# Eight-core attention and mixture-of-experts layer: later casts, attention heads inside tiles, and a wide first norm in place

## The edit

The nine cast blocks go out in four parts of 4, 1, 2 and 2; the last part stands behind the first three loads of the ring. Attention heads are issued at places listed in `HEAD_AT`: entry (n, 0) is in the middle of TensorE's tile n, (n, 1) behind it. The residual rows of x are asked for after 28 query tiles alone; the wait for all 32 stands at the second half. The sum of y takes two tiles in one operation, the sum of squares is one tile behind, and the norm works in place on 2 tiles (first half) or 4 tiles (second half) by one operation each for mean and scale. The second half's statistics come after 8 of 16 steps of the first down tiles, and ScalarE runs one small Gelu ahead of the down projection.

```diff
-CAST_PARTS = [CAST[0:4], CAST[4:6], CAST[6:9]]
+CAST_PARTS = [CAST[0:4], CAST[4:5], CAST[5:7], CAST[7:9]]
+HEAD_AT = {(16 + f, 0): f - 3 for f in range(3, 15)}
+HEAD_AT |= {(30, 1): 12, (31, 0): 13, (31, 1): 14}
+HEAD_AT |= {(32 + oc, 1): oc - 2 for oc in range(2, 14)}
+HEAD_AT |= {(46, 0): 12, (46, 1): 13, (47, 0): 14, (47, 1): 15}
...
+    def ys(th, oc, n):
+        return rA[:, th * 8192 + oc * 512:th * 8192 + (oc + n) * 512]
+    def over(a, n):
+        return a.unsqueeze(1).to_broadcast((128, n, 512))
+    def x2_of(th, oc):
+        return 8 + oc // 4 + 1 if th else oc // 2 + 1
...
                        jc == 0, jc == 15)
+                if jc == 7 and (n, 0) in HEAD_AT:
+                    attn_head(0, HEAD_AT[n, 0])
...
+            if n == 16:
+                den_mm(0, 14)
+                den_mm(0, 15)
             if f >= 2:
                 den_mm(th, f - 2)
-            if th == 1 and f >= 1:
-                attn_head(0, f - 1)
-            if n == 15:
-                den_mm(0, 14)
-                den_mm(0, 15)
-        attn_head(0, 15)
-        den_mm(1, 14)
-        den_mm(1, 15)
+            if (n, 1) in HEAD_AT:
+                attn_head(0, HEAD_AT[n, 1])
...
+                if n == 0 and fc == 4:
+                    attn_head(0, 15)
+                elif n == 0 and fc == 8:
+                    den_mm(1, 14)
+                elif fc == 7 and (32 + n, 0) in HEAD_AT:
+                    attn_head(1, HEAD_AT[32 + n, 0])
             t.then_inc(s_w, 1)
-            if th == 0:
-                attn_head(1, oc)
-            elif oc == 0:
+            if n == 0:
+                den_mm(1, 15)
+            elif n == 16:
                 ln_stats(0)
+            elif (32 + n, 1) in HEAD_AT:
+                attn_head(1, HEAD_AT[32 + n, 1])
...
-        down3(0, 13)
+        down3(0, 8)
         ln_stats(1)
-        down3(13, 16)
+        down3(8, 16)
...
+        act(e, pre[:], epsc[:], AF.Gelu)
...
         def ln1(i):
-            th, oc = i // 16, i % 16
+            th, n = (0, 2) if i < 8 else (1, 4)
+            oc = n * (i - 8 * th)
...
-            tt(e, tmp[oc % 2], y1(th, oc), mean, ALU.subtract).then_inc(s_l1, 1)
+            y = ys(th, oc, n).rearrange("p (o c) -> p o c", c=512)
+            tt(e, y, y, over(mean, n), ALU.subtract).then_inc(s_l1, 1)
             e.wait_ge(s_l1, i + 1)
-            tt(e, y1(th, oc), tmp[oc % 2], rstd, ALU.mult).then_inc(s_x2, 1)
+            tt(e, y, y, over(rstd, n), ALU.mult).then_inc(s_x2, 1)
+
+        def sum2(th, oc):
+            e.wait_ge(s_sqr, 16 * th + oc + 1)
+            if oc == 1:
+                tt(e, S2[th], sqt[0], sqt[1], ALU.add).then_inc(s_s2, 1)
+            else:
+                e.wait_ge(s_s2, 15 * th + oc - 1)
+                tt(e, S2[th], S2[th], sqt[oc % 2], ALU.add).then_inc(s_s2, 1)
...
-        ring(RING[0:6])
+        ring(RING[0:3])
+        cast(CAST_PARTS[3])
+        ring(RING[3:6])
...
             if n == 0:
                 e.wait_ge(s_q, 28)
+            elif n == 16:
                 e.wait_ge(s_sq, 32)
```

More of the change, by code:

```diff
@@ L296, in build_nc @@
           [msl(1024 + i * 512) for i in range(4)]]
-    S1 = [rA[:, 14336:14848], msl(4096)]
-    S2 = [rA[:, 14848:15360], msl(4608)]
+    S1 = [rA[:, 14336:15360], msl(4096, 1024)]
+    S2 = [rA[:, 15360:15872], msl(5120)]
     sqt = [msl(3072), msl(3584)]
     mean, rstd = msl(0), msl(512)
-    tmp = [msl(5120), msl(5632)]
+    pre = sb("pre", (128, 1), F32)
     def y1(th, oc):
         return rA[:, th * 8192 + oc * 512:th * 8192 + oc * 512 + 512]
+    def ys(th, oc, n):
[4 more added lines that the diff above has]
+        return 8 + oc // 4 + 1 if th else oc // 2 + 1
     def x2b(th, oc):
@@ L669, in ln_stats @@
                 e.wait_ge(s_ln, 3)
-            e.wait_ge(s_s1, 15 * th + 15)
+            e.wait_ge(s_s1, 8 * th + 8)
             e.wait_ge(s_s2, 15 * th + 15)
-            mm(e, bank[6][:], matf, S1[th], True, True).then_inc(s_st, 1)
+            mm(e, bank[6][:], matf, S1[th][:, 0:512], True, True).then_inc(s_st, 1)
             mm(e, bank[7][:], matf, S2[th], True, True).then_inc(s_st, 1)
@@ L726, in router @@
             for jc in range(16):
-                e.wait_ge(s_x2, 16 * th + jc + 1)
+                e.wait_ge(s_x2, x2_of(th, jc))
                 q = 32 * (jc % 4)
@@ L981, in scalar @@
             i = n % 2
+            if (n, 0) in HEAD_AT:
+                head(HEAD_AT[n, 0])
             e.wait_ge(s_q, n + 1)
@@ L990, in scalar @@
             act(e, t3[i], t2[i], AF.Exp).then_inc(s_qx, 1)
-            if th == 1 and f >= 1:
-                head(f - 1)
+            if (n, 1) in HEAD_AT:
+                head(HEAD_AT[n, 1])
         head(15)
@@ L1000, in x2_copy @@
             th, oc = i // 16, i % 16
-            e.wait_ge(s_x2, i + 1)
+            e.wait_ge(s_x2, x2_of(th, oc))
             if oc == 0:
@@ L1010, in scalar @@
             th, oc = n // 16, n % 16
+            if (32 + n, 0) in HEAD_AT:
+                head(16 + HEAD_AT[32 + n, 0])
             e.wait_ge(s_y, n + 1)
@@ L1020, in scalar @@
             if th == 0:
-                head(16 + oc)
+                if (32 + n, 1) in HEAD_AT:
+                    head(16 + HEAD_AT[32 + n, 1])
             elif oc == 0:
                 ln_sqrt(0)
-            else:
-                x2_copy(oc - 1)
+            elif oc % 2 and oc > 1:
+                x2_copy(oc - 3)
+                x2_copy(oc - 2)
+        x2_copy(14)
         x2_copy(15)
         ln_sqrt(1)
+        act(e, pre[:], epsc[:], AF.Gelu)
         def down_gelu(d):
@@ L1040, in grow_copy @@
                 e.wait_ge(s_lgm, 2)
-                e.wait_ge(s_x2, 32)
+                e.wait_ge(s_x2, 12)
             act(e, grow(ti), bankh[GROW_BANK[ti]][:], AF.Copy).then_inc(s_gra, 1)
@@ L1227, in vector @@
             tt(e, sq(th, f), t1[i], t3[i], ALU.add).then_inc(s_sq, 1)
-            if th == 1 and f >= 1:
-                head(f - 1)
-            if n == 15:
+            if (n, 1) in HEAD_AT:
+                head(HEAD_AT[n, 1])
+            if n == 16:
                 rden(0)
         head(15)
-        rden(1)
         def ln_stat(th):
@@ L1239, in ln_stat @@
                 e.wait_ge(s_at, 32)
+            else:
+                e.wait_ge(s_x2, 8)
             e.tensor_copy(mean, bank[6][:]).then_inc(s_ln, 1)
@@ L1249, in ln1 @@
         def ln1(i):
-            th, oc = i // 16, i % 16
+            th, n = (0, 2) if i < 8 else (1, 4)
+            oc = n * (i - 8 * th)
             if oc == 0:
                 e.wait_ge(s_ln, 4 * th + 4)
-            if i >= 2:
-                e.wait_ge(s_x2, i - 1)
-            tt(e, tmp[oc % 2], y1(th, oc), mean, ALU.subtract).then_inc(s_l1, 1)
+            y = ys(th, oc, n).rearrange("p (o c) -> p o c", c=512)
+            tt(e, y, y, over(mean, n), ALU.subtract).then_inc(s_l1, 1)
             e.wait_ge(s_l1, i + 1)
-            tt(e, y1(th, oc), tmp[oc % 2], rstd, ALU.mult).then_inc(s_x2, 1)
+            tt(e, y, y, over(rstd, n), ALU.mult).then_inc(s_x2, 1)
[3 more added lines that the diff above has]
+                tt(e, S2[th], sqt[0], sqt[1], ALU.add).then_inc(s_s2, 1)
+            else:
+                e.wait_ge(s_s2, 15 * th + oc - 1)
+                tt(e, S2[th], S2[th], sqt[oc % 2], ALU.add).then_inc(s_s2, 1)
         for n in range(32):
             th, oc = n // 16, n % 16
+            if (32 + n, 0) in HEAD_AT:
+                head(16 + HEAD_AT[32 + n, 0])
             e.wait_ge(s_w, n + 1)
@@ L1264, in vector @@
                ALU.add).then_inc(s_y, 1)
-            if oc == 1:
+            if n == 0:
+                rden(1)
+            if oc % 2 and oc > 1:
                 e.wait_ge(s_y, n + 1)
[L1267 to L1276, removed]
+                if oc == 3:
+                    if th:
+                        e.wait_ge(s_hb, 32)
+                    tt(e, S1[th], ys(th, 0, 2), ys(th, 2, 2),
+                       ALU.add).then_inc(s_s1, 1)
+                else:
+                    e.wait_ge(s_s1, 8 * th + oc // 2 - 1)
+                    tt(e, S1[th], S1[th], ys(th, oc - 1, 2),
+                       ALU.add).then_inc(s_s1, 1)
+            if oc > 1:
+                sum2(th, oc - 1)
+            if oc == 15:
+                e.wait_ge(s_s1, 8 * th + 7)
+                tt(e, S1[th][:, 0:512], S1[th][:, 0:512], S1[th][:, 512:1024],
+                   ALU.add).then_inc(s_s1, 1)
+                sum2(th, 15)
             if th == 0:
-                head(16 + oc)
+                if (32 + n, 1) in HEAD_AT:
+                    head(16 + HEAD_AT[32 + n, 1])
             elif oc == 0:
                 ln_stat(0)
-            else:
-                ln1(oc - 1)
-        ln1(15)
+            elif oc % 2 == 0:
+                ln1(oc // 2 - 1)
+        ln1(7)
         def lgt_copy(th):
@@ L1289, in vector @@
         ln_stat(1)
-        for i in range(16, 31):
+        for i in range(8, 12):
             ln1(i)
         lgt_copy(0)
-        ln1(31)
```

## The program it belongs to

```python
# x: (4, 2048, 2048) f32; 16 heads of 128, 4 groups of keys and values
q, k, v = x @ Wq.T + bq, x @ Wk.T + bk, x @ Wv.T + bv
sq, sk = elu(q) + 1, elu(k) + 1                 # linear attention
kv, k_sum = einsum('bhsd,bhse->bhde', sk, v), sk.sum(axis=2)
attn = (sq @ kv) / (sq . k_sum + 1e-6)
x = layernorm(x + attn @ Wo.T)                  # the first norm
h = x @ down_w + down_b                         # 2048 -> 1024
gate, which = top2(softmax(x @ router_w + router_b - 1e-7 * cost))   # 8 experts
moe = sum_k gate_k * (gelu(gelu(h) @ w1 + b1) @ w2 + b2)
moe += 0.1 * (gelu(gelu(h) @ shared_w1 + shared_b1) @ shared_w2 + shared_b2)
out = layernorm(x + moe @ up_w + up_b + gelu(x) @ core_w + core_b)
```

## Where the time went without the edit

| quantity | value |
|---|---|
| time, median of 3 (lowest to highest) | 1176.97 us (1170.62 to 1177.76) |
| profiled execution: own time, span of its slowest core | 1175.1 us, 1173.5 us |
| TensorE busy in the span | 1048.7 us (89%) |
| share of 16 DMA engines taken by GpSimd's queue | 87.2% |
| chain that ended last | PE 65%, DMA 25% |
| TensorE busy, 210 to 290 us (end of queries, first output tiles) | 74.94 of 80 us |
| TensorE busy, 530 to 600 us (first expert groups) | 64.48 of 70 us, DMA share 1.07 |
| a cast of 512 KB, issue to landing (median) | 85.2 us |

### Its profile

How to read it: one execution, slowest core, us unless ns; L and a number is a source line. 1 busy time by engine, 2 the same in 40 slices (tenths; PEclk the granted TensorE clock), 3 DMA queues, 4 the chain that set the end, 5 groups by cost and what they waited for, 6 DMA issues and landing times.

```text
span 1173.5 us, 19594 instructions; the slowest of 8 cores (1144.5 to 1173.5 us)
## 1 busy us (share of the span) xinstructions
PE 1048.7 (89%) x7106; PEld 585.8 (50%) x7106; DVE 434.3 (37%) x731; ACT 281.0 (24%) x487; POOL 233.5 (20%) x328
## 2 busy tenths in 40 slices
PE   5899998997999949989889969999999987987995
PEld 2344443432344413535568846655567666753442
DVE  0343434444668838301642111212212211122567
ACT  0110132342223315323721101111011111112234
POOL 7000320203001010062122222111112222226000
PEclk9999999998999979989999989999999999897998
DMA  9999999999999999779999999999999999998937
GB/s 143 170 178 164 154 181 128 141 122 145 152 173 140 152 165 174 112 187 178 169 167 180 166 195 157 180 192 204 219 210 221 198 214 221 212 215 266 168 98 190
DMA packets 99286, 205.29 MB, mean 175 GB/s; under 512 B 7601, under 2 KB 12465, under 8 KB 99186
## 3 DMA queue, kind: packets, MB, share of 16 engines
q0 software_dynamic: 78400, 165.70, 87.2%
q1 hardware_dynamic: 20786, 38.25, 11.7%
HBM read 310.61 MB, written 46.40 MB: 304 GB/s over the span
## 4 chain that ended last, share of the span: by engine, by line
PE 65%; DMA 25%; issue 3%; DVE 3%; another core or an unknown queue 2%; ACT 1%; POOL 1%; ACTq 0%; DVEq 0%; POOLq 0%; SPq 0%
PE bk L147 63%; DMA rC<-wts 11%; DMA rA<-x 4%; DMA ms<-x 3%; DMA rS<-wts 2%; DMA rE<-wts 2%; DMA rD<-wts 2%; PE bk L823 1%; DVE rA L155 1%; PE bk L751 1%; DVE ms L155 0%; DVE rA L1416 0%; ACT ms L151 0%; ACT rC L151 0%
## 5 line engine op out<-in xcount | busy, mean ns | idle before, releaser
L151 ACT ACTIVATE rC<-bk,sml 128x192 bf16<-128x192 f32 (+3 forms) x160 | 76.8, 481 | 379.9 <-PE bk L147 376.9
L147 PE MATMUL bk<-rC 128*128 128x512 bf16 (+5 forms) x928 | 154.1, 323 | 12.0 <-DMA rC<-wts 10.3
L147 PE MATMUL bk<-rD,rB 128*128 128x128 bf16 x2048 | 121.7, 221 | 11.7 <-DMA rD<-wts 9.3
L147 PEld LDWEIGHTS bk<-rD,rB 128*128 128x128 bf16 x2048 | 118.2, 99 | 17.9 <-issue 16.5
L147 PEld LDWEIGHTS bk<-rC 128*128 128x128 bf16 (+1 forms) x928 | 86.7, 99 | 73.4 <-issue 23.5
L155 DVE TENSOR_TENSOR rA<-rA,bk 128x512 f32<-128x512 f32 x64 | 43.7, 684 | 177.9 <-PE bk L147 177.9
L147 PE MATMUL bk<-rE,rC 128*128 128x512 bf16 (+1 forms) x424 | 97.2, 384 | 5.2 <-issue 1.7
L147 PE MATMUL bk<-rC,rE 128*128 128x192 bf16 (+3 forms) x608 | 84.1, 297 | 4.5 <-DMA rE<-wts 4.5
L147 PE MATMUL bk<-rD,rA 128*128 128x512 bf16 x256 | 61.4, 391 | 19.8 <-DMA rA<-x 19.8
L147 PEld LDWEIGHTS bk<-rC,rE 128*128 128x128 bf16 x608 | 56.7, 99 | 28.7 <-issue 6.0
L147 PEld LDWEIGHTS bk<-rE,rC 128*128 128x128 bf16 (+1 forms) x424 | 41.6, 100 | 56.7 <-issue 13.0
(11 more groups left out here) (153 smaller groups left out, 1262.9 us busy)
## 6 DMA issues: line engine op xcount, KB each, us to landing
rE<-wts POOLq DMA_DIRECT2D x62, 512.0 KB, 22.0
rC<-wts POOLq DMA_DIRECT2D x58, 512.0 KB, 23.4
wb<-wts POOLq DMA_DIRECT2D x36, 512.0 KB, 85.2
rD<-wts POOLq DMA_DIRECT2D x32, 512.0 KB, 23.0
rS<-wts POOLq DMA_DIRECT2D x30, 512.0 KB, 61.1
rA<-x POOLq DMA_DIRECT2D x16, 512.0 KB, 47.9
yd<-ms SPq DMA_DIRECT2D x16, 512.0 KB, 9.4
out<-rA SPq DMA_DIRECT2D x32, 256.0 KB, 3.9
```

Of the source, the lines that this page charges most:

```text
L147: return e.matmul(o, lt, r, start=a, stop=z, skip_group_check=skip)
L151: return e.activation(o, i, f, **kw)
```

## On the chip

The edit saved 1.4% of the run time.

The changed kernel takes 1156.12 us, median of 4 (1152.96 to 1161.20), against 1176.11 us for the kernel before beside it: ratio 0.9862, 95% interval 0.9826 to 0.9899. The prediction was 1157 us. Runs in which one die of the chip ran at a lower clock are left out of all times here; where only one or two of an experiment remain, no interval is given.

What follows compares the result with a forecast made beforehand. It took the kernel for a chain of TensorE tiles that DMA must feed, weights and casts sharing one GpSimd queue. Sum: 1177 - 26 + 6 = 1157 us, 8 times in 10 within 1143 to 1174.

Steps and rivals of the forecast that it cites:

- The wait for the down weights: TensorE's stand-still after the output projection, 411 to 429 us: with two cast blocks out from ahead, 16 us gained.
- the low clock: Granted clock of 0.61 at 411 to 429 us and 0.91 in the 36 us behind: 3 us gained.
- The early request for x: Asking four query tiles earlier starts the 14.19 us load some 16 us sooner; TensorE's idling of about 5 us gained.
- Heads, sums and norm: VectorE's waits and fixed costs taken off the path: 2 us gained together, an estimate.
- What stands against it: Deferred casts behind the ring's first loads: about 16 of 25 us find room, the other 9 delay scatter and expert rows; 6 us lost.
- The forecast of the other side: Queue already full through the experts, scatter waits the whole 25 us, early x slows output weights: 1181 us, called less likely.

## Review

### Why the prediction came out right, and what was wrong inside it

**The main cause of the gain.** The changed kernel takes 1156.1 us instead of 1176.1 because two of the nine blocks of weights that are cast ahead of time now go through GpSimd's DMA queue while that queue would otherwise run empty. The queue idled 19.3 us per core between 380 and 570 us before and 5.1 us after, 14.2 of the 20 us gained; from 570 to 1000 us it idles under 2 us in either kernel, so an early gap cannot be made good later. With the two blocks issued a little later still, behind the scatter of routed rows, the gap came back (24.8 us) and the gain was gone: 1.0029 times the kernel before (0.9971 to 1.0087), although the first expert's rows were read 22 us earlier than in the changed kernel. With the two blocks not cast at all, TensorE's front and the gap stayed as in that run, and the last stage started 37.6 us earlier. In the kernel before and in three variants (the casts alone moved; all but the casts changed; the casts behind the scatter) the start of the last stage less the idle time lies between 1013.8 and 1017.7 us, and at 1011.5 us in the changed kernel, from one execution each. Two variants run on a slower chip have 1035.0 and 1027.4 us, so the sum is not shown to hold from chip to chip.

**The wait for the down weights.** The prediction counted 16 us for TensorE's stand-still at 411 to 429 us, in which it waited for the down weights, and 3 us for the low clock in and behind it. The stand-still did go, for the reason named: twelve casts instead of twenty stand ahead of those weights. With the casts alone moved the wait is gone, and with the casts alone put back it is there again (15.6 us). But this is where the step failed: it took a wait of TensorE for a cost of the same size. TensorE was 32.5 us ahead of the kernel before at the eighth down tile, and 9.6 us ahead when the first expert's rows were read. Seven tenths of the lead (22.9 us) turned into another wait, and the clock fell there instead (0.64 at 500 to 520 us on one core, 1.00 in the kernel before).

**The early request for x.** Asking for the residual rows of x four query tiles earlier was priced at 5 us. With the request put back behind all query tiles the ratio to before is 0.9858 (0.9797 to 0.9918), against 0.9862 with it early: no difference that these runs resolve. TensorE lost 8 to 10 us of its lead and then waited less for the scatter. The mechanism was read rightly, the path was not.

**Heads, sums and norm.** Attention heads inside tiles, sums that no longer wait for the square and the wider norm were put at 2 us together, an estimate. That was too small for TensorE: the fourth query tile of the second half ends 5.1 us earlier. What they are worth at the end is not resolved: with these parts and the early x, but the casts in their old place, two runs took 1163.6 and 1180.6 us against 1170.6. The output tiles ended no earlier than before there, because TensorE then waited 4.4 to 14.1 us (mean of the cores 10.7) for the last output weights, ahead of which eight casts stand instead of four, and again for the down weights. The prediction had no term for this: with fewer casts ahead of the output weights, as in the changed kernel, this wait is on no core, and TensorE keeps the time that the other parts save.

**What stands against it.** The prediction put the deferred casts at 25 us of the queue's time, of which about 16 would find room and the rest would delay the scatter of the routed rows by 6 us. The room was nearly right: 14.2 us. The delay was mis-sized: from the last scatter issue to the reading of the first rows it takes 29.3 us instead of 6.0, 23 us more and not 6. One reason is the 25 us, taken at 166 GB/s, the rate at which weights were landing: while the casts were under way the cores moved 103 to 120 GB/s at a nearly full share, and leaving the two blocks out was worth 37.6 us. Of about 38 us, 14 found room, and the 24 us left over are of the size of the added wait. The total of 1157 us fitted by luck, because TensorE's lead was under-sized as well (32.5 and not 26 us), and because the experts gave back 9.4 us, from 9.6 us ahead at their start to 19.0 us at their end.

**Why the scatter waits.** Its sixteen DMAs are issued between 469.60 and 490.10 us on the slowest core and the last lands at 525.4 us; ahead of the last of them in the same queue stand eight casts and loads of rB and rD. The page "DMA: Bandwidth & Descriptors" of the Trainium skill, section "SWDGE vs HWDGE vs iDMA", says that GpSimd's DMAs have only one queue allocated. The trace agrees: the last scatter takes 35.31 us to land, and with the eight casts moved behind the scatter the time from issue to reading falls to 5.5 us. That kernel was the slower one (1.0029 times the kernel before), as was the one with the casts spread out behind the scatter (1.0105), so taking the wait away by a later place for the casts cost more than the wait.

**The forecast of the other side.** The strongest case for no gain held that the queue is full through the experts and that what is deferred is paid there. That is what happens, but only for casts deferred past the gap: with the casts behind the scatter TensorE waits 27.5 us for one place's weights, and with the casts spread out among the experts' loads the ratio is 1.0105 (1.0051 to 1.0160).

**What stays open.** Idle time accounts for 14 of the 20 us, and the account was drawn up after the result. In the runs made to test it, it foresaw the idle time with the casts spread (22.7 us), but not the start of the last stage there (1057.7 and not 1042 us), and not that a later request for x would leave the idle time as it was. Of the other 6 us nothing was shown; the earlier TensorE may give the queue a better mix of transfers. Whether casts spread among the weight loads cost more than casts in one piece is not resolved: 1.0105 (1.0051 to 1.0160) and 1.0029 (0.9971 to 1.0087) overlap.

### What to carry to other kernels

Where one DMA queue is behind for hundreds of microseconds, keep its account and not TensorE's: find the windows in which its share is under 1 while work for it was known, and move work into them. Size that work by the rate at which transfers of its own kind move: the casts here ran at some 110 GB/s where weight loads ran at 160. A wait that is taken away upstream of such a queue can come back downstream (here 22.9 of 32.5 us), so compare the two traces at several landmarks before a gain is counted. And a new long wait in the faster kernel need not be a loss: here taking it away by moving the casts cost about 20 us.

### What the runs showed of the hardware

Casts of f32 to bf16 from DRAM into DRAM moved fewer bytes per microsecond than loads that convert into the core's memory: in the changed kernel the eight cores moved 103 to 120 GB/s between 435 and 465 us, while the casts were under way (DMA share 0.94 to 1.00), and 155 to 163 GB/s between 410 and 430 us (1.04 to 1.07). So the written bytes say too little: two blocks are 4.2 MB, and with them left out the last stage started 37.6 us earlier in one execution each, though two later blocks were then read as f32; the estimate from 166 GB/s had been 25 us. And the kernel before differed by 11 us between two chips (medians of 7, 1170.64 and 1181.86 us), as much as most of the parts under test.
